# A graph network on one core: a scan's constant read from PSUM, one copy issued a quad sooner, and a weighting cut into two halves

**Trace summary.** The page is one execution under the profiler, slowest core; times in us unless marked ns, Lnnn a source line. Parts: engine busy times, 40 slices in busy tenths (PEclk is TensorE's granted clock), DMA queues, the critical chain, the costliest instruction groups (busy, mean ns, idle before and its releaser), DMA issues. The chain is left out here.

```text
span 6807.2 us, 123986 instructions
## 1 busy us (share of the span) xinstructions
PE 5045.9 (74%) x42653; PEld 4595.8 (68%) x42654; DVE 4070.2 (60%) x8514; ACT 1945.1 (29%) x3229; POOL 4407.6 (65%) x4309
## 2 busy tenths in 40 slices
PE   1556556565565679999889999768878888878885
PEld 1555555555555569899789998657777777767775
DVE  5556555565555477777777777744444445444446
ACT  1444444344444443333343333300000000000002
POOL 2677777777777535555345555267777777777771
PEclk6777777777777789999999999867777767776775
DMA  7666666666666367777477777433232333333321
GB/s 160 221 230 217 224 229 224 234 217 229 233 223 229 133 219 271 260 261 266 165 279 261 258 268 268 141 95 81 78 79 78 81 81 82 81 81 81 79 75 46
DMA packets 672628, 1194.13 MB, mean 175 GB/s; under 512 B 215794, under 2 KB 469742, under 8 KB 659138
## 3 DMA queue, kind: packets, MB, share of 16 engines
q1 hardware_dynamic: 444910, 836.66, 35.1%
q0 software_dynamic: 137216, 285.72, 14.7%
q10 hardware_dynamic: 90324, 69.76, 3.2%
HBM read 920.33 MB, written 271.41 MB: 175 GB/s over the span
## 5 line engine op out<-in xcount | busy, mean ns | idle before, releaser
L761 POOL DMA_INDIRECT work<-table,idx x1584 | 1526.2, 964 | 1134.0 <-DVE idx L882 474.0
L1562 POOL DMA_INDIRECT work<-table,idx x1616 | 1682.4, 1041 | 619.7 <-issue 511.0
L1095 PE MATMUL wps<-work 128*128 128x136 f32 x10404 | 1631.0, 303 | 189.4 <-ACT work L953 176.7
L850 DVE TENSOR_TENSOR work<-nps,ring 128x544 f32<-128x544 f32 (+1 forms) x1326 | 941.4, 710 | 1124.3 <-PE wps L1095 1071.5
L1095 PEld LDWEIGHTS wps<-work 128*128 128x128 f32 x10404 | 1400.3, 203 | 259.5 <-ACT work L953 213.6
L751 POOL DMA_INDIRECT slots_d<-xden x1088 | 1181.2, 1086 | 388.6 <-issue 322.0
L953 ACT ACTIVATE work<-work 128x512 f32<-128x512 f32 (+1 forms) x1326 | 822.3, 620 | 1644.1 <-DVE work L854 1571.7
L854 DVE TENSOR_TENSOR work<-nps,ring 128x512 f32<-128x512 f32 (+1 forms) x1326 | 895.6, 675 | 55.1 <-PE nps L1084 53.9
L1646 DVE TENSOR_TENSOR ring<-nps,work 128x1024 f32<-128x1024 f32 x202 | 247.3, 1224 | 980.2 <-DMA work<-table,idx 975.9
L1584 PE MATMUL nps<-we,work 128*128 128x256 f32 x1616 | 675.1, 512 | 136.6 <-ACT work L1783 136.6
L1084 PE MATMUL nps<-zall,xden 128*128 128x128 bf16 (+1 forms) x10404 | 727.3, 219 | 11.5 <-DVE zall L895 11.5
(11 more groups left out here) (258 smaller groups left out, 5481.8 us busy)
## 6 DMA issues: line engine op xcount, KB each, us to landing
ring<-slots_d SPq DMA_DIRECT2D x102, 3315.0 KB, 13.6
work<-in_edge_attr SPq DMA_DIRECT2D x195, 512.0 KB
xden<-in_edge_attr SPq DMA_DIRECT2D x136, 512.0 KB, 4.8
slots_d<-xden SPq DMA_DIRECT2D x68, 994.5 KB
onehot_d<-work ACTq DMA_DIRECT2D x408, 128.0 KB
work<-in_edge_attr SPq DMA_DIRECT2D x201, 256.0 KB, 2.8
work<-table,idx POOLq DMA_INDIRECT x3200
slots_d<-xden SPq DMA_DIRECT2D x68, 663.0 KB
```

What stands on the lines that cost most here:

```text
L761: nc.gpsimd.indirect_dma_start(gx[:, s, j * D:(j + 1) * D], None, table, bass.IndirectOffsetOnAxis(ap=idx[:, s, j:j + 1], axis=0),).then_i ...
L850: nc.vector.tensor_tensor(edst[:, i, 0:n, :], iotap.unsqueeze(1).to_broadcast([P, n, SW]), slotted[:, par, q * QT:q * QT + n, D:D + 1].to_ ...
L1095: last = nc.tensor.matmul(wps[par][:, 0:SW], emsg[:, i, t * D:(t + 1) * D], edst[:, i, t, :], start=(q == 0 and t == 0), stop=(q == QUADS ...
L1562: nc.gpsimd.indirect_dma_start(gx[:, s, j * DH:(j + 1) * DH], None, table2, bass.IndirectOffsetOnAxis(ap=idx[:, s, j:j + 1], axis=0)).then ...
```

**Old kernel.**

| what | before |
|---|---|
| median of three runs | 6800.7 us (6789.97 to 6814.16) |
| profiled execution, its own time | 6808.96 us |
| profiled execution, span | 6807.2 us |
| busy share of the span: PE, DVE, ACT, POOL | 74%, 60%, 29%, 65% |
| first layer, supergroups, 170 to 2380 us | 2210 us, granted clock 0.76 |
| the layers after it, 2600 to 4450 us | 1850 us, granted clock 0.98 |
| attention, 4450 to 6740 us | 2290 us, granted clock 0.71 |
| 800 to 2000 us: waits of line 751 on the `pairs` copies | 13.2 us over 16 waits, the longest 3.5 us |
| 5000 to 6400 us: line 1747, VectorE one-hot, mean of 128 | 693 ns |
| 5000 to 6400 us: waits of POOL line 1562 on the index copies | 4.6 us over 15 waits |
| 5000 to 6400 us: waits of line 1646 on the gathered rows | 595.3 us over 123 waits |
| 5000 to 6400 us: the same on PE | 4.2 us, once |

**Task.**

```python
# network 1: three layers
for i in range(3):
    msg = relu(x[src] + edge_attr)                      # 206250 x 128
    aggr = segment_sum(msg, dst, 6250)
    h = relu(bn((x + aggr) @ W1[i] + b1[i]))
    x = bn(h @ W2[i] + b2[i])                           # relu between layers
# network 2: attention over the edges, 4 heads of 32
x_proj = (concat([nfeats[src], efeats]) @ Wp.T + bp).reshape(-1, 4, 32)
e = sum(x_proj * attn, -1)
alpha = exp(e - segment_max(e, dst)[dst]) / segment_sum(...)[dst]
h_neigh = segment_sum(x_proj * alpha[:, :, None], dst, 6250)
# then a projection, relu, layer norm and residual
```

**Patch.** A copy of the constant 1.0 is put beside the other constants that the kernel already keeps in a PSUM bank, and the scan of the count reads it there. The fourth copy of edge places is issued by ScalarE after quad 7, not 8. The weighting of a group is two instructions of half the size, with the additions of the group before between them; TensorE waits for each half.

```diff
+        onep = nps[:, 3, 2 * P + SW:2 * P + SW + 1]
...
                             link.step(nc.vector.tensor_tensor_scan(
-                                cum.rearrange("p s c -> p (s c)"), onec[:, 0:1].to_broadcast([P, NT * SGC]),
+                                cum.rearrange("p s c -> p (s c)"), onep.to_broadcast([P, NT * SGC]),
                                 inblk.rearrange("p s c -> p (s c)"), 0.0, ALU.mult, ALU.add))
...
+                    nc.vector.tensor_copy(onep, onec[:, :])
...
-                            if l == 0 and not end and q in (4, 8):
-                                pairs(m + 1, 1 - par, q // 4 + 1)
+                            if l == 0 and not end and q in (4, 7):
+                                pairs(m + 1, 1 - par, 2 if q == 4 else 3)
...
                     pe.wait_ge(s_h3[s], n + 1)
-                    pe.wait_ge(s_m3[s], n + 1)
+                    pe.wait_ge(s_m3[s], n * 2 + 1)
                     pe.wait_ge(s_a3[s], n + 1)
                     for j in range(J):
+                        if j == J // 2:
+                            pe.wait_ge(s_m3[s], n * 2 + 2)
                         nc.tensor.matmul(wps[s][:, 0:WIN], msg[:, s, j * D:(j + 1) * D], hot[:, s, j, :],
                                          start=(j == 0), stop=(j == J - 1))
...
+
+                    def weighted(half):
+                        lo, hi = half * GE // 2, (half + 1) * GE // 2
+                        nc.vector.tensor_tensor(
+                            msg[:, s, lo:hi].rearrange("p (q d) -> p q d", d=HD),
+                            ring_rows(m, q)[:, lo:hi].rearrange("p (q d) -> p q d", d=HD),
+                            exc[:, m, q * J * H + lo // HD:q * J * H + hi // HD].unsqueeze(2).to_broadcast(
+                                [P, J * H // 2, HD]),
+                            ALU.mult).then_inc(s_m3[s], 1)
+
                     v.wait_ge(s_exc, (b + 1) * 16)
-                    nc.vector.tensor_tensor(
-                        msg[:, s, :].rearrange("p (q d) -> p q d", d=HD),
-                        ring_rows(m, q).rearrange("p (q d) -> p q d", d=HD),
-                        exc[:, m, q * J * H:(q + 1) * J * H].unsqueeze(2).to_broadcast([P, J * H, HD]),
-                        ALU.mult).then_inc(s_m3[s], 1)
-
+                    weighted(0)
                     if q in (1, 2) and not (isinstance(b, int) and b == B):
                         v.wait_ge(s_sc, (b + 1) * 4 + 2 * q)
                     if q > 0:
                         add_window(b, q - 1)
...
                         v.wait_ge(s_f3, b)
+                    weighted(1)
```

**Predicted.** GpSimd was taken to bound both changed stages, the first layer and the attention. From 6801 us, 80 for the scan's constant, 10 for the earlier copy and 35 for the halves came off: 6676 us, range 6635 to 6735.

**Effect.** Faster: a run takes 2.3% less time than it did.

The changed kernel took 6644.5 us (median of four runs, 6635.5 to 6650.3) against 6799.4 us before: a ratio of 0.9766, 95% interval 0.9752 to 0.9781, or 155 to 159 us less. The profiled execution has a span of 6648.5 us against 6807.2.

The account below looks back on a forecast made before the run.

Parts of the forecast that it names:

- The step that GpSimd bounds both stages: First layer and attention: GpSimd's busy and idle times fill the windows of 1200 and 1400 us, so it sets the pace.
- The term of 80 us for the constant in PSUM: First layer's scan: reading its constant from PSUM frees GpSimd 2.5 us in each of 32 supergroups, 80 us.
- 10 us more for that copy: First layer: the fourth copy of places, about 2.5 us sooner, protects the gain and saves some waits of 0.7 us a supergroup.
- The term of 35 us for the halves: Attention's weighting: halves save 0.26 us a group, 53 us over 202 groups, counted as 35 for tight index copies.
- GpSimd was taken to meet VectorE at random: Attention: GpSimd arrives every 1.25 us and is held to the end of any running two-SBUF instruction, of 0.69 or 1.22 us.
- the sum of 0.79: Attention: reckoned loss per group of eight gathers from locks of 0.69 and 1.22 us, against 0.74 lost; with halves 0.53.
- A third was taken off for index copies that come just in time: Attention: index copies come under 1 us ahead of need, so 35 us were counted instead of 53.
- The step that the second half comes later, but TensorE has slack: Attention: the second half follows the additions and their waits, harmless since line 1646's addition waits for gathered rows, hardly for TensorE.
- The rival by which it gets slower: Scan still holds GpSimd; second half delays TensorE and index copies by 0.3 us a group: 6860 us; chance of slower 0.02.

**Why the prediction came out right, and where a term of it was off.**

The main cause: GpSimd issues the indirect DMAs (scatters in the first layer, gathers in the attention) that set the pace of both stages, and a scatter or gather that meets a running VectorE instruction with two operands in SBUF stands still until that ends. The change takes one long such instruction, the scan, out of the first layer and cuts another, the weighting, in two in the attention. The scans had held up 32 scatters for 80.3 us in all and hold none now; the weighting had held up 151 gathers for 126.7 us, and its halves hold 204 for 63.5. GpSimd's busy time fell by 159 us (4407.6 to 4248.6), the span by 158.7. The kernel took 6644.5 us instead of 6799.4; 6676 was forecast, with 6635 to 6735.

**The step that GpSimd bounds both stages.** Right. In 800 to 2000 us its work and fixed gaps fill the window before and after, with 586 scatters before and 614 after. In the attention 1028 gathers went into 1400 us before, 1056 after.

**The term of 80 us for the constant in PSUM (2.5 us in each of 32 supergroups), kept by the earlier copy of edge places, and 10 us more for that copy.** The sum is right: the profiled first layer ended 90.1 us sooner, and the kernel with scan and copy changed but the weighting in one piece took 6715.1 us, a ratio of 0.9871, 88 us below before. The 80 us came as described. The scan takes as long as ever (3411 ns); only the scatter in it went from about 3.5 to 0.96 us. The 10 us beside them did not come as described, so that this term fits is luck: they were to come out of the waits on the copies, and these stayed (13.2 us in 1200 before, 14.5 after; the idle time before all scatters 388.6 and 388.0 us). The scatters' busy time fell by 88.2 us, 8 more than the scans had held; about 6 of these are 33 scatters that meet the multiplication of the ranks, a few instructions after the scan, later in its run, and so are held for less (34.0 to 28.1 us in all). And 10 us is no more than profiles of one and the same first layer differ by (up to 12 us). The Trainium skill, "SBUF — State Buffer", section "Who interferes with whom", states that a VectorE instruction with two SBUF inputs contends with a GpSimd instruction that reads SBUF, and that one with at most one SBUF input, outside the 2-port modes, does not. The traces agree: a scatter issued during the scan lasted 3.48 us with both inputs in SBUF and 0.96 us with one in PSUM, and during a multiplication with both in SBUF 2.16 us.

The split into 80 and 10 is not what each edit is worth alone, and the forecast did not take it so: the earlier copy was to keep the gain from being eaten. It does, and for more than was expected. With the constant back in SBUF the changed kernel took 6721.0 us (76 more), with the copy back behind quad 8 it took 6723.3 us (79 more), and with both back 6735.3 us. By these times each by itself is worth 18 to 20 us, with overlapping intervals, and the two together 101. The reason stands in the waits: with the short scan and the late copy, GpSimd waited for the copies 56.2 us in 1200, against 14.5 in the changed kernel, or 2.2 us more a supergroup, nearly the 2.5 that the scan had given. Before, it waited 13.2 us: the scan had held it up long enough for the copy to be ready. That the copy does not come sooner with the short scan, since it hangs on VectorE, TensorE and ScalarE, is argued from the program.

**The term of 35 us for the halves (0.26 us in each of 202 groups, 53 us, less a third).** This term was under-sized. Halves alone took 58 us off the kernel (6735.3 us, ratio 0.9914), and the attention went from 2199.2 to 2137.3 us between its first and last gather. What the weighting held fell from 126.7 to 63.5 us, 0.31 us a group. Two steps of the term failed:

- GpSimd was taken to meet VectorE at random. It does not: with the weighting in one piece, of 151 held gathers half start under 0.24 us into it and none over 0.62 us, though it lasts 1.22. VectorE's run over a group is started by landing gathers (in the changed kernel 86 of 132 times in 1400 us), which is the likely reason; nothing was run to shift it. Random meeting gives 0.60 us a group for the weighting and 0.19 for the one-hot, the comparison that builds the matrix of zeros and ones ahead of it; the traces have 0.63 and 0.05. So the sum of 0.79 came near the measured loss of 0.74 by luck, as one part was too large and the other too small. For the halves it gives 0.34, the trace 0.31.
- A third was taken off for index copies that come just in time. GpSimd's waits for them only rose from 4.6 to 11.5 us in 1400, so the third should have stayed in.

**The step that the second half comes later, but TensorE has slack.** Right in what it costs, not in the waits. With the additions between the halves, in four kernels with the same attention, VectorE waited 123.8 to 182.9 us for TensorE ahead of the additions, over the whole attention, and 64.6 to 71.6 us in the kernels without anything between, the one before among them. But the time did not follow these waits: the four attentions took 2134.2 to 2138.6 us, and the one with the most waiting 2137.3.

The additions between are no part of the gain; they cost some of it, in another way. With both halves ahead of the additions the kernel took 6621.1 us, 23 less. There the second half holds up 3 gathers (2.4 us), and with the additions between 61 to 71 (18.4 to 20.0 us): it then starts 1.7 to 1.9 us after the first, when the next gathers are being issued. A gather let go at the end of the first half is not held by the second that follows at once: it starts 0.20 us into the first and lasts 1.31 us, not 1.87. Of the 23 us, 16 are seen in the attention of the two profiles; the rest is of the size by which profiles of one and the same first layer differ (12 us).

**The rival by which it gets slower, as the scan still holds GpSimd and TensorE sets the index copies back.** The scan did not hold it, and the waits for index copies rose by 7 us in 1400.

What stays open: 28 of the 79 us that the late copy costs, as its only trace is of its fastest execution; and what the one-hot's 10.2 to 14.6 us would give, which was not tried in pieces or with its constant in PSUM. With the weighting in four adjacent quarters the kernel took 6602.3 us, and the quarters held gathers for 20.6 us in all.

**What to carry to other kernels.**

Where GpSimd issues the indirect DMAs that set the pace, look for single issues that last longer than the rest, and for the VectorE instruction that ends with them: if both its inputs are in SBUF, move one (even a broadcast constant) to PSUM, or cut the instruction, with nothing between the pieces: a later piece is one more place to be held at. When an engine comes sooner, see what it reaches just in time: the gain is paid out only if that is moved too. Here undoing either of two such edits cost 76 and 79 us of the 101 that both are worth, so the worth of a pair is found by undoing both. Don't reckon collisions at random where one engine's start is released by the other's work; count the held instructions in the trace.

**What the runs showed of the hardware that was not expected.**

- Two instructions with both inputs in SBUF, one right behind the other, are no single hold: with the weighting in one piece of 1.22 us a gather lasted 1.83 to 1.93 us, with two pieces back to back 1.31 us, with four 1.03.
- A gather is held only near its start. The 151 gathers that the weighting held in the kernel before ended 0.82 to 0.83 us after the weighting did, and a free gather lasts 0.95 us; so what can be held is its first 0.13 us or so, an estimate from these two figures, and a VectorE instruction that starts later does not touch it.
- Cutting cost VectorE little: one weighting takes 1.22 us, two halves 1.28, four quarters 1.42.
